# A two-layer graph attention kernel: which engine's queue issues the stores of edge bytes in the first layer

## The edit

In the first layer, the store of the edge bytes is taken off SyncE's queue and issued by ScalarE. ScalarE issues the store of block g - 1 behind its `find_edges(g)`, after a wait for the event that VectorE's `find_next_edges(g - 1)` gives. The loads stay on SyncE, which waits for the same event before each.

```diff
         @block.sync
         def _(sp):
             src = adj.rearrange("(s k c) p n -> s c p k n", k=strips, c=nb)
-            to = edge_bytes.rearrange("(s k c) p n -> s c p k n", k=strips, c=nb)
...
-            def store_edges(g):
-                p, c = divmod(g, nb)
-                sp.wait_ge(next_edge_ready, g + 1)
-                sp.dma_start(to[p, c, :, :, :], by_strip(next_edge[g % STORES])
-                             ).then_inc(edge_stored[g % STORES], 16)
...
             for g in range(blocks):
                 p, c = divmod(g, nb)
-                store_edges(g)
                 if g + ADJS < blocks:
                     load_adj(g + ADJS)
...
         @block.scalar
         def _(act):
+            to = edge_bytes.rearrange("(s k c) p n -> s c p k n", k=strips, c=nb)
+
+            def store_edges(g):
+                p, c = divmod(g, nb)
+                act.wait_ge(next_edge_ready, g + 1)
+                act.dma_start(to[p, c, :, :, :],
+                              next_edge[g % STORES][:, :].rearrange("p (k n) -> p k n", k=strips)
+                              ).then_inc(edge_stored[g % STORES], 16)
...
                     take_low(p - 1)
                 compare(g)
                 find_edges(g)
+                store_edges(g - 1)
+            store_edges(blocks - 1)
             take_low(passes - 1)
```

## The program it belongs to

```python
# layer 0
Wh = X @ Ws
e = leaky_relu(Wh @ a[:d] + (Wh @ a[d:]).T, 0.2)
e = where(A > 0, e, -9e15)
x = layernorm(x + softmax(e, axis=1) @ Wh)
# layer 1
h = (x @ W.T).reshape(n, 4, 32)
e = leaky_relu(e_src[:, None, :] + e_dst[None, :, :], 0.2)
e = where((adj == 0)[:, :, None], -inf, e)
x = layernorm(x + einsum('ijh,jhd->ihd', softmax(e, axis=1), h))
```

## Where the time went without the edit

| what | before |
|---|---|
| time, median of 3 runs | 2549.1 us (2547.22 to 2552.07) |
| the profiled execution: its time, its span | 2549.37 us, 2547.6 us |
| busy share of TensorE, VectorE, ScalarE | 92%, 88%, 84% |
| DMA of the whole span, mean | 260 GB/s |
| stretch from 200 to 400 us: TensorE, VectorE, ScalarE busy | 195.66, 164.41, 165.51 of 200 us |
| the same stretch: share of the DMA engines, rate | 0.96, 359 GB/s |
| stretch from 50 to 200 us: TensorE, VectorE, ScalarE busy | 139.37, 143.48, 144.65 of 150 us |
| load of one adjacency block, from issue to landing, median | 9.7 us |
| store of one block's edge bytes, from issue to landing, median | 4.2 us |

### Its profile

How to read it: one execution, slowest core, us unless ns; L and a number is a source line. 1 busy time by engine, 2 the same in 40 slices (tenths; PEclk the granted TensorE clock), 3 DMA queues, 4 the chain that set the end, 5 groups by cost and what they waited for, 6 DMA issues and landing times.

```text
span 2547.6 us, 104645 instructions
## 1 busy us (share of the span) xinstructions
PE 2346.0 (92%) x49481; PEld 2326.6 (91%) x49481; DVE 2237.8 (88%) x2243; ACT 2144.3 (84%) x1643; POOL 39.3 (2%) x25
## 2 busy tenths in 40 slices
PE   4999999999999999669999999999999999988986
PEld 4999999999999999569999999999999999988986
DVE  7998888888878888589999999999998999898996
ACT  6998887878877888279999989999998999888784
POOL 0000000000000000000000000000000000000000
PEclk7999999999999999889999999999999999999998
DMA  6999999999999999356765766676667656756653
GB/s 232 334 341 347 369 348 354 360 355 354 348 356 347 363 344 368 108 168 216 234 220 197 225 217 215 204 228 211 211 209 225 225 202 208 232 192 223 224 178 123
DMA packets 296301, 663.56 MB, mean 260 GB/s; under 512 B 59520, under 2 KB 93120, under 8 KB 261056
## 3 DMA queue, kind: packets, MB, share of 16 engines
q1 hardware_dynamic: 295872, 656.88, 73.3%
HBM read 578.03 MB, written 78.81 MB: 258 GB/s over the span
## 4 chain that ended last, share of the span: by engine, by line
PE 30%; ACT 11%; DVE 9%; issue 7%; DMA 0%; POOL 0%; POOLq 0%; DVEq 0%
PE l_bank L1094 16%; ACT l_mask L888 10%; PE l_bank L1091 9%; DVE l_mask L959 3%; DVE l_mask L968 3%; PE l_bank L1084 2%; PE l_bank L1087 2%; ACT l_values L899 0%; DVE l_stats L1009 0%; DVE l_sums L986 0%; ACT l_low L908 0%; DVE l_rest L949 0%; DVE l_sums L995 0%; DVE l_neg L976 0%; ACT l_values L894 0%
## 5 line engine op out<-in xcount | busy, mean ns | idle before, releaser
L888 ACT ACTIVATE l_mask<-l_s_rows,l_t_neg 128x2048 int8<-128x2048 f32 x640 | 1226.7, 1997 | 98.9 <-PE l_bank L1094 80.7
L1091 PE MATMUL l_bank<-l_values,l_edge 128*128 128x66 f16 x12288 | 1094.4, 193 | 56.7 <-DVE l_sums L986 26.0
L1091 PEld LDWEIGHTS l_bank<-l_values,l_edge 128*128 128x128 fp8e4 x12288 | 1079.6, 97 | 49.4 <-DVE l_mask L968 42.9
L1094 PE MATMUL l_bank<-l_values,l_mask 128*128 128x132 f16 x12288 | 1097.0, 221 | 5.1 <-issue 4.9
L1094 PEld LDWEIGHTS l_bank<-l_values,l_mask 128*128 128x128 fp8e4 x12288 | 1083.1, 97 | 17.7 <-issue 17.5
L701 PE MATMUL l_bank<-l_values,l_mask 128*128 128x129 f16 x8192 | 942.3, 221 | 61.7 <-DVE l_neg L584 44.9
L701 PE MATMUL l_bank<-l_values,l_neg 128*128 128x129 f16 x8192 | 941.9, 221 | 0.0
L701 PEld LDWEIGHTS l_bank<-l_values,l_mask 128*128 128x128 fp8e3 (+1 forms) x8192 | 636.5, 99 | 70.4 <-DVE l_neg L584 52.6
L968 DVE SCALAR_TENSOR_TENSOR l_mask<-l_mask,l_edge 128x2048 int32<-128x2048 int32 x256 | 586.2, 2290 | 91.1 <-ACT l_mask L888 64.3
L701 PEld LDWEIGHTS l_bank<-l_values,l_neg 128*128 128x128 fp8e3 (+1 forms) x8192 | 638.7, 99 | 0.0
L488 ACT ACTIVATE l_mask<-l_s_rows,l_t_neg 128x1024 int8<-128x1024 f32 x512 | 545.9, 1138 | 101.5 <-PE l_bank L701 101.1
(11 more groups left out here) (82 smaller groups left out, 631.2 us busy)
## 6 DMA issues: line engine op xcount, KB each, us to landing
l_adj_sb<-adj SPq DMA_DIRECT2D x128, 2048.0 KB, 9.7
l_edge<-edge_bytes SPq DMA_DIRECT2D x256, 1024.0 KB, 5.3
edge_bytes<-l_next_edge SPq DMA_DIRECT2D x128, 512.0 KB, 4.2
l_s_rows<-score_rows SPq DMA_DIRECT2D x16, 1024.0 KB, 9.0
l_feat_t<-x_t SPq DMA_DIRECT2D x8, 512.0 KB, 6.6
l_s_rows<-score_rows SPq DMA_DIRECT2D x8, 512.0 KB, 10.2
l_x_sb<-x SPq DMA_DIRECT2D x8, 512.0 KB, 11.9
x<-l_x_sb SPq DMA_DIRECT2D x8, 512.0 KB, 11.8
```

The costliest lines, as they stand in the source:

```text
L888: last = nc.scalar.activation(tile_of(mask[g % MASKS], t), row_of(p), ACT.Sign, bias=bias_of(g, t), scale=-1.0)
L1091: nc.tensor.matmul(banks[b][:, below_at:below_at + C], lhs(edges), below, start=begin and within == 0, stop=False, skip_group_check=True)
L1094: last = nc.tensor.matmul(banks[b][:, above_at:below_at + C] .rearrange("p (k c) -> p k c", k=2), lhs(pos), both, start=False, stop=end, s ...
```

## On the chip

Run time stayed within half a per cent, up by 0.41%.

The kernel became slower: 2561.5 us (median of 6 runs, 2554.3 to 2566.1) against 2550.5 us (median of 6, 2547.2 to 2552.8), a ratio of 1.0041 with a 95% interval of 1.0023 to 1.0059, some 10.5 us (5.9 to 15.0). Measured a second time, on the chip of the later experiments, the change gave a ratio of 1.0055 (1.0038 to 1.0072), 14.0 us. The two intervals overlap; the loss is about 10 to 14 us.

What follows compares the result with a forecast made beforehand. From the second pass on, TensorE and the transfers were taken to share the bound. 2549.1 - 10 + 6 + 6 = 2551 us, put at 2552 because ScalarE also catches up later after a boundary; range 2535 to 2567.

Steps and rivals of the forecast that it cites:

- The direction: Whole kernel: chances given as faster 0.28, within 0.2% 0.34, slower 0.38.
- What bounds the stretch: First layer from the second pass on: TensorE (busy 195.66 of 200 us) and transfers (DMA engines at 0.96) share the bound.
- The gain of an earlier load: Seven later passes: load issued 0.41 us sooner, not behind its store, recovers an estimated 10 us, at most about 18.
- The issue on ScalarE in the first pass: First pass, where ScalarE has nearly no idle time: 16 store issues cost up to 6 us.
- The take-out at pass boundaries: Seven boundaries: ScalarE waits for edge bytes before taking out sums, VectorE's take-out begins 0.8 us later; about 6 us.
- The strongest way to the other side: Two queues overlap reads and writes, loads land over a microsecond sooner, nearly all TensorE's late work goes: about 2533 us.

## Review

### Why the prediction was right in direction and too small

The prediction was 2552 us, likelier slower than faster, from a gain of 10 us (loads issued sooner) against two costs of 6 us each (issuing on ScalarE in the first pass, the take-out at pass boundaries). Measured were 2561.5 us against 2550.5, 10.5 us slower, and 14.0 us when repeated.

**The direction was in part luck.** The gain and one of the costs weren't there, and the time lies inside a range that is 32 us wide. Without the gain the same sum gives 2561 us, the measured time, but that agreement is chance as well: the first pass's 6 us were not found on ScalarE.

**What bounds the stretch: right.** It said that TensorE and the transfers share the bound of the first layer from the second pass on. From 200 to 1000 us the loads of 2 MB and stores of 512 KB move with all else at about 355 GB/s before and 351 after, and a block takes 7.67 us before and 7.76 to 7.79 after.

**The gain of an earlier load: wrong, and this is the step that failed.** The prediction held that a load issued 0.41 us sooner, with no 512 KB store ahead of it, would land sooner, worth an estimated 10 us. The load was issued 0.41 us sooner, and landed 10.60 us after the event that frees its buffer where it had landed at 10.49. With one queue kept and the load merely issued ahead of the store, the kernel was 5.1 us slower (1.8 to 8.4) and the load landed at 10.71 us. The rows of before had a sign of it, the DMA engines' share of 0.96; from one landing to the next it was 7.7 us before and 7.8 after. The earlier start brought no earlier landing, as the load ahead was still on its way: by the same records that one landed 2.3 us after the issue before the change and 2.8 us after it with the change. The Trainium skill says, in "DMA: Bandwidth & Descriptors", section "Issuing engines are not separate DMA queues", that transfers issued by different engines run on the same 16 DMA engines and interleave, and that only the issuing time is saved. The trace agrees: the 0.41 us of issuing was saved, and nothing else.

**The issue on ScalarE in the first pass, up to 6 us: not there.** Two blocks took 16.04 us before and after; the issue of 0.47 us lies beneath the running instruction, and for 15 blocks VectorE's edge bytes were written within 0.3 us of the time before. Those of the last block came 1.7 us late (174.0 us against 172.3), as the next block's load had landed 1.8 us later (169.4 us against 167.7). So what the first pass lost came from a load, not from ScalarE. With stores a block later and no wait on ScalarE that load landed just as late, at 169.7 us.

**The take-out at pass boundaries: mechanism right, size too small.** It gave 0.8 us at each of seven boundaries, 6 us. VectorE idled 1.0 us at each, 7.0 us in all where it had idled none, and TensorE's waits for the sums rose from 16.5 to 26.3 us, 9.8 us (27.9 us when repeated). The longer stalls also lengthened the time at the lower clock: around one boundary the mean granted clock was 0.74 and not 0.87, and over the stretch it was about 31 us (38 when repeated) and not 20. With the wait at the boundaries alone added to the kernel before it became 3.6 us slower (0.8 to 6.6), with the wait in every block 5.1 (2.3 to 7.9).

**What took the place of the gain.** With the take-out moved back ahead of the wait, and the stores still issued by ScalarE at the event that also starts the load, the kernel stayed 11.5 us slower (7.9 to 15.1). With the stores issued 2.9 us after that event, from the same queue and with the same waits of ScalarE, it was 4.9 us slower (2.3 to 7.7). So the main cause is the order of the transfers: a load that starts together with its block's store and not behind it. It is worth some 6.6 us by these two timed runs (uncertain by about 4.5) and 6.2 us by the end of the first layer in their traces, where the load landed 10.70 us after the event against 10.58. With one queue and the load merely put ahead of the store, no compute engine touched, the first layer ended 6.7 us later in the trace. TensorE's clock does not explain it: with the take-out moved back it spent only 17 us at the lower level, less than before the change. The wait ahead of the take-out stands second. In the profile of the change it is VectorE's 7.0 us of idle time, and moving the take-out back brought the end of the first layer 4.1 to 7.4 us forward.

**What stays open.** By the timed runs, moving the take-out back gained nothing (11.5 us against 10.5 and 14.0, each uncertain by 4), though the first layer in its trace ended at 1048.8 us against 1052.9 and 1056.2. The two parts need not add up. The five other variants were all timed 3.6 to 5.1 us slower than the kernel before, also the one with late stores and no wait (4.1 us), whose first layer ended only 0.2 us later in the trace; for the two with the wait alone it ended 1.7 and 1.9 us later. The rest of the program, which none of them touches, took 1504.9 to 1516.6 us in the nine traces. So a few us of each timed loss, the 3.6 us of the wait at the boundaries among them, may have nothing to do with the changed layer; no run of an unchanged kernel, built anew, tells. Nor does any trace say why a load without a store ahead lands later, by 0.1 to 0.2 us. And the moment of the store is not quite isolated: the late stores also had a fourth buffer (though in no trace did VectorE wait for one), and no run issued them at the event from a queue that belongs to no compute engine.

**The strongest way to the other side** was that two queues would overlap reads and writes and bring the time to 2533 us. No variant was faster than before: with stores on the second queue and no waiting at all it was 4.1 us slower (1.3 to 6.9).

### What to carry to other kernels

When the DMA engines are nearly full, look at the time from one landing to the next before you value an earlier issue. In this kernel it stayed at 7.7 to 7.8 us: the earlier issue was worth nothing, and its new order with the store cost. When a transfer is moved to a compute engine's queue, look less at the issue than at the wait in front of it: list what stands behind that wait in program order, above all the rare instructions that another engine waits for, such as the take-out of sums at the end of a pass. Where the transfer has to be issued there, try it a block later, so that the wait is met already: here that took the loss from 10 to 14 us down to 4.1 us, but it never became a gain.

### What the runs showed of the hardware

An issue of a transfer from ScalarE (0.47 us in the trace) ran beneath an instruction in progress and did not lengthen the first pass's two blocks (16.04 us both). Where ScalarE was idle, after the wait, the next instruction began 0.5 us later (issue at 304.61, take-out at 305.12), so there it was paid in full.

The busy share of the DMA engines was no measure of what they moved. From 175 to 1030 us it was 0.94 before and 0.99 with the load ahead of the store on one queue, and the rate was 352 GB/s in both; the first layer of the second ended 6.7 us later. With the stores a block late the share was 0.97, at 353 GB/s.
